# Graph network kernel: layer 0's first attribute and node loads issued in the setup, and a different order of VectorE's work in layer 0's steps

## The diff under test

The three buffers of attributes and the three of node rows, with their semaphores, are made before the setup, and SyncE issues their first loads (4.6 MB in 12 transfers) at the end of its list in the setup; in layer 0's block it issues only the later ones. VectorE's blanking of the weight tiles goes from ahead of layer 0's first step to step 9. In each step `one_hot` comes ahead of `add`.

```diff
--- before.py
+++ after.py
@@ -216,7 +216,22 @@
         nrm = sb("nrm", [R, ET])
         tmpA, tmpB = sb("tmpA", [P, MUL]), sb("tmpB", [P, MUL])
         mlp2_in = sb("mlp2_in", [P, 4 * MUL])
+        xs = [sb(f"xs{h}", [R, QD, TC, D]) for h in range(QS)]
+        ea = [sb(f"attr{h}", [R, G, D]) for h in range(EP)]
+        x_load = [sem(f"nodes_loaded{h}") for h in range(QS)]
+        e_load = [sem(f"attr_loaded{h}") for h in range(EP)]
         AHEAD0 = 2
+
+        def load_attributes(sp, i):
+            for lo, hi in split_rows():
+                sp.dma_start(ea[i % EP][lo:hi, :, :], ea_tiles[lo:hi, i * G:(i + 1) * G, :])\
+                    .then_inc(e_load[i % EP], 16)
+
+        def load_nodes(sp, q):
+            for lo, hi in split_rows():
+                sp.dma_start(xs[q % QS][lo:hi, :, :, :].rearrange("p a j d -> p (a j) d"),
+                             x_tiles[lo:hi, q * QD * TC:(q + 1) * QD * TC, :])\
+                    .then_inc(x_load[q % QS], 16)
 
         def gather_rows(pool, k):
             for j in range(TC):
@@ -281,6 +296,9 @@
                     load(next_i[0:ROWS - 1, 1, :], dst[1 + half:1 + E - R].rearrange("(e p) -> e p", p=R), s_next)
                     load(next_i[ROWS - 1:ROWS, 1, 0:R - 1], dst[1 + E - R:E].rearrange("(e p) -> e p", e=1), s_next)
                     load(eps_in[:, :], eps.rearrange("(a b) -> a b", a=1), s_load)
+                    for i in range(EP):
+                        load_attributes(sp, i)
+                        load_nodes(sp, i)
                 @block.gpsimd
                 def _(pool):
                     pool.memset(ident[:, :], 0.0).then_inc(s_pool, 1)
@@ -660,9 +678,7 @@
 
         with layer0:
             sb, pb, sem = own0
-            xs = [sb(f"xs{h}", [R, QD, TC, D]) for h in range(QS)]
             ax = sb("ax", [R, QD, TC, D])
-            ea = [sb(f"attr{h}", [R, G, D]) for h in range(EP)]
             ring = sb("message_ring", [R, RING + 1, D])
             hot = [sb(f"hot{b}", [R, G, R]) for b in range(3)]
             z = [sb(f"z{b}", [R, TC, D + 4]) for b in range(4)]
@@ -674,13 +690,11 @@
             p_gram = pb("p_gram")
             p_iota = pb("p_iota")
             i_placed = sem("iota_placed")
-            x_load = [sem(f"nodes_loaded{h}") for h in range(QS)]
             sums_load = sem("slow_sums_loaded")
             s_blank, s_load, s_wload = sem("tiles_blanked"), sem("norm_weights_loaded"), sem("weights_loaded")
             s_sqn, s_nrm = sem("norm_squared"), sem("norm_ready")
             s_embx = sem("exponent_ready")
             s_dve = sem("weights_dve_step")
-            e_load = [sem(f"attr_loaded{h}") for h in range(EP)]
             m_sum, m_ready = sem("messages_summed"), sem("messages_ready")
             o_ready, a_done = sem("one_hot_ready"), sem("messages_added")
             z_ready, z_used, t_copied = sem("z_ready"), sem("z_used"), sem("z_transpose_copied")
@@ -738,18 +752,15 @@
 
                         def attributes(i):
 
-                            wait_reuse(sp, m_sum, 2 * (i - EP) + 2)
-                            for lo, hi in split_rows():
-                                sp.dma_start(ea[i % EP][lo:hi, :, :], ea_tiles[lo:hi, i * G:(i + 1) * G, :])\
-                                    .then_inc(e_load[i % EP], 16)
+                            if i >= EP:
+                                sp.wait_ge(m_sum, 2 * (i - EP) + 2)
+                                load_attributes(sp, i)
 
                         def nodes(q):
 
-                            wait_reuse(sp, z_ready, (q - QS + 1) * QD)
-                            for lo, hi in split_rows():
-                                sp.dma_start(xs[q % QS][lo:hi, :, :, :].rearrange("p a j d -> p (a j) d"),
-                                             x_tiles[lo:hi, q * QD * TC:(q + 1) * QD * TC, :])\
-                                    .then_inc(x_load[q % QS], 16)
+                            if q >= QS:
+                                sp.wait_ge(z_ready, (q - QS + 1) * QD)
+                                load_nodes(sp, q)
 
                         def store(c):
                             k, _ = stored_slot(c)
@@ -876,8 +887,10 @@
 
                     def program(slow):
                         ch.n = 0
-                        blank_weights()
                         if slow:
+                            for h in range(EP):
+                                dve.wait_ge(e_load[h], 32)
+                            blank_weights()
                             direction_norms()
                             for g in range(EPAIRS // EMB_STEP):
                                 embedding_exponents(g)
@@ -888,6 +901,8 @@
                                     weights()
                             return
                         for a in range(NC + 6):
+                            if a == 9:
+                                blank_weights()
                             if a == 31:
                                 direction_norms()
                             if a == 33:
@@ -896,10 +911,10 @@
                                 weights()
                             if a % 2 and 37 <= a < 37 + 2 * (EPAIRS // EMB_STEP):
                                 embedding_exponents((a - 37) // 2)
+                            if 0 <= a - 4 < NC:
+                                one_hot(a - 4)
                             if a % 2 == 0 and a // 2 < EC:
                                 add(a // 2)
-                            if 0 <= a - 4 < NC:
-                                one_hot(a - 4)
                             if 0 <= a - 6 < NC:
                                 z_sum(a - 6, False)
 
```

## The program it belongs to

```python
# layer 0 (x: 50000x128, edge_attr_128: 25000x128, H = 256)
msg  = relu(h[src] + edge_attr)
aggr = segment_sum(msg, dst, num_segments=n)
z = (1.0 + eps) * h + aggr
z = relu(batchnorm(z @ W1, g1, b1))
z = relu(batchnorm(z @ W2, g2, b2))
x = layernorm(x + (z + h))
# layer 1: messages from an MLP of edge_weight and the direction of edge_attr_3,
# segment_sum over dst, output weights; then
x = layernorm(x + layer1(x, edge_attr_3, edge_weight, src, dst))
```

## Where the time went without the edit

| what | value |
|---|---|
| time, median of 3 | 1457.06 us (1448.08 to 1462.11) |
| profiled execution | 1464.93 us, span 1463.3 us |
| busy over the span | PE 80%, VectorE 80%, ScalarE 59%, GpSimd 53% |
| granted TensorE clock, mean | 0.9 of full |
| last VectorE instruction of the setup | starts at 22.68 us |
| first VectorE instruction of layer 0's block | starts at 29.17 us |
| first add of edge chunks 0 and 1 | 36.46 us, after 1.83 us of waiting for attributes |
| PE busy, 29 to 60 us, 60 to 100, 100 to 150, 150 to 200, 200 to 250 | 12.45, 40.00, 45.93, 42.52, 50.00 us |
| VectorE busy in the same stretches | 13.50, 27.04, 38.70, 47.26, 35.03 us |
| DMA share in the same stretches | 1.05, 0.86, 1.13, 0.95, 1.00 |
| two successive `moments` on PE | start at 301.45 and 304.52 us |

### Profiler output for the unedited kernel

The page is one execution under the profiler, slowest core; times in us unless marked ns, Lnnn a source line. Parts: engine busy times, 40 slices in busy tenths (PEclk is TensorE's granted clock), DMA queues, the critical chain, the costliest instruction groups (busy, mean ns, idle before and its releaser), DMA issues. The chain is left out here.

```text
span 1463.3 us, 27431 instructions
## 1 busy us (share of the span) xinstructions
PE 1173.9 (80%) x7693; PEld 1031.7 (71%) x7693; DVE 1172.2 (80%) x2556; ACT 858.3 (59%) x1707; POOL 781.9 (53%) x643
## 2 busy tenths in 40 slices
PE   3699899999699999994544444079999999999981
PEld 1699799999577777773433333058888888888871
DVE  4567977776499999995867667149999999999992
ACT  0222322222478888883567777433677777777755
POOL 5888888881245555551333333288866566566000
PEclk9999999999799999997656665579999999999996
DMA  3999999993344444424999998463566666666433
GB/s 87 178 203 248 234 217 235 227 241 106 112 127 133 141 133 140 140 98 125 275 303 305 301 301 278 123 98 66 124 145 141 142 142 142 142 142 142 117 98 100
DMA packets 266570, 247.09 MB, mean 169 GB/s; under 512 B 38082, under 2 KB 254194, under 8 KB 260194
## 3 DMA queue, kind: packets, MB, share of 16 engines
q1 hardware_dynamic: 166835, 147.86, 42.5%
q0 software_dynamic: 36000, 51.67, 14.2%
q10 hardware_dynamic: 63609, 46.01, 10.4%
HBM read 155.43 MB, written 89.60 MB: 167 GB/s over the span
## 5 line engine op out<-in xcount | busy, mean ns | idle before, releaser
L1469 POOL DMA_INDIRECT x1g<-x_after_layer,src_all x200 | 277.0, 1385 | 145.5 <-PE p_xt L1519 84.4
L1304 ACT ACTIVATE norm_o<-norm_u,norm_nb,norm_var 125x128 f32<-125x128 f32 x800 | 321.1, 481 | 13.9 <-DVE norm_nb L1294 10.5
L223 POOL DMA_INDIRECT xg<-in_x_dram,src_all x200 | 258.6, 1293 | 71.6 <-issue 70.1
L1560 PEld LDWEIGHTS p_agg<-message_ring,hot 125*125 125x125 f32 x1600 | 188.6, 190 | 36.5 <-issue 33.4
L1398 PE MATMUL p_r<-ident,r 128*125 128x128 f32 x400 | 93.6, 424 | 146.3 <-POOL r L1372 132.5
L921 PE MATMUL p_agg<-message_ring,hot 125*125 x1600 | 192.9, 274 | 17.3 <-DVE hot L858 17.3
L1560 PE MATMUL p_agg<-message_ring,hot 125*125 x1600 | 195.2, 278 | 8.5 <-DVE norm_u L1698 8.5
L921 PEld LDWEIGHTS p_agg<-message_ring,hot 125*125 125x125 f32 x1600 | 184.2, 189 | 17.6 <-issue 17.6
L1398 PEld LDWEIGHTS p_r<-ident,r 128*125 128x125 f32 x400 | 87.2, 306 | 152.9 <-issue 89.8
L1246 DVE BATCH_NORM_STATS2 norm_st<-norm_u 125x6 f32<-125x128 f32 x800 | 173.1, 279 | 4.4
L1095 POOL TENSOR_TENSOR zt_rest<-zt_in,zt_rounded 128x500 fp32r<-128x500 f32 x75 | 120.5, 1607 | 85.7 <-ACT zt_rounded L1136 85.7
(11 more groups left out here) (206 smaller groups left out, 2419.6 us busy)
## 6 DMA issues: line engine op xcount, KB each, us to landing
xs<-in_x_dram SPq DMA_DIRECT2D x25, 896.0 KB
x2s<-in_x_dram SPq DMA_DIRECT2D x25, 896.0 KB
x_after_layer<-norm_o POOLq DMA_DIRECT2D x25, 896.0 KB, 9.8
x3s<-x_after_layer SPq DMA_DIRECT2D x25, 896.0 KB
out_dram<-norm_o ACTq DMA_DIRECT2D x25, 896.0 KB
z_transposed<-zt SPq DMA_DIRECT2D x75, 250.0 KB, 7.3
zt_in<-z_transposed SPq DMA_DIRECT2D x75, 250.0 KB
z_transposed<-y ACTq DMA_DIRECT2D x75, 250.0 KB, 2.3
```

The lines of the kernel that those rows point to most:

```text
L223: pool.indirect_dma_start(out=xg[k % ES][:, j, :], out_offset=None, in_=x, in_offset=bass.IndirectOffsetOnAxis(ap=src_all[:, k * TC + j:k ...
L1304: ins = act.activation(self.o[h][:, b % QD, j, :], self.u[b][:, j, :], ACT.Identity, bias=self.nb[h][:, g:g + 1], scale=self.var[h][:, g:g ...
L1469: pool.indirect_dma_start(out=xg[k % ES][:, j, :], out_offset=None, in_=x1_dram, in_offset=bass.IndirectOffsetOnAxis(ap=src_all[:, k * TC ...
L1560: mm = pe.matmul(p_agg[c % 2][0:R, j * D:(j + 1) * D], hot[c % HOTS][:, 2 * j + k, :], ring[:, k:k + RING, :][:, bass.ds(at[j], 1), :] .re ...
```

## On the chip

Change in run time: +0.71%.

| | before | with the change |
|---|---|---|
| median of 20 runs each | 1457.24 us (1446.84 to 1467.29) | 1466.21 us (1460.51 to 1477.01) |
| span of the profiled execution | 1463.3 us | 1464.6 us |
| first VectorE instruction of layer 0's block | 29.17 us | 36.97 us |
| last transpose of layer 0 starts | 371.21 us | 377.80 us |
| first matmul of layer 1's MLP starts | 948.16 us | 948.21 us |

The ratio is 1.0071, 95% interval [1.0049, 1.0094]: 10.3 us slower, between 7.1 and 13.7 us. A ratio here is not the quotient of the two medians printed beside it, which for these runs is 1.0062, or 9.0 us. The two profiled executions differ by only 1.3 us, because the one of before was a long one and its stages behind layer 0 took 6.5 us more. The stages up to the end of layer 0, where the change acts, are therefore compared on their own.

A forecast was written before the change was run, and what follows sets the result against it. Layer 0 was taken as bounded by TensorE's idle start, then TensorE beside slightly slower gathers, then VectorE's once-only work from step 31. 1457 us less 4 in layer 0 plus 1 for setup gave 1454 us, range 1445 to 1463 us.

The forecast's parts named there:

- the length of SyncE's issue: In the setup: SyncE's issue of the moved loads takes 20 to 24 us from about 3 us, ending between 23 and 27 us.
- The charge: At the setup's end: barrier and later gathers may come up to 4 us later; 1 us was added to the time.
- the way to the other side: Setup stretched 5 us or more by SyncE and loaded queues, gathers winning nothing, time near 1461 us; no separate chance given.
- 4 us of gain inside layer 0: At layer 0's end: 4 us saved, from `z_sum` starting 2.1 us earlier and rows landing up to 3 us sooner.
- The start: Layer 0's start: VectorE about 3.6 us earlier, chunk 2 landing near 40 us, TensorE's steady work some 6 us earlier.
- this limit: In layer 0: GpSimd's gathers take about 6.3 us per edge chunk, slightly slower than TensorE's 6.14 us, and start no earlier.
- up to 3 us of faster landing at chunk 15: In layer 0 at chunk 15: `z_sum` could start up to 3 us earlier still if the gathered rows land sooner.
- The order of VectorE's steps: In layer 0's steps: the new order takes one one-hot, 1.2 us, out of the way of `z_sum`.

## Looking back

### Why the prediction was wrong

It said 1454 us, 3 us less than before; the change made the kernel 0.71% [0.49%, 0.94%] slower, 1466.21 us against 1457.24 us.

**The main cause.** SyncE issues the moved loads, 4.6 MB in twelve transfers, inside the setup, and these issues don't end until 31.5 us, where VectorE had ended the setup at 22.8 us. The barrier between setup and layer 0 waits for SyncE, so layer 0's block starts at 36.97 us instead of 29.17 us, 7.8 us later, and layer 0's last transpose starts 6.6 us later (377.80 against 371.21 us). Delaying the unchanged kernel's setup by 8.7 us with thirteen blankings of an unused tile moved that transpose by 8.4 us and the time by a ratio of 1.0061 [1.0028, 1.0095], no less than the change itself in the same comparison, 1.0041 [1.0017, 1.0066]. Leaving the node rows out of the setup and loading only the attributes there gave the old start of the block back (29.18 us) and a ratio of 0.9967 [0.9934, 1.0000].

**The first step that failed: the length of SyncE's issue.** The prediction added up 20 to 24 us from the issues in layer 0 and had SyncE end between 23 and 27 us. It was 28.5 us, from 3.01 to 31.51 us, above even the 25.7 us that its highest row would give (5.3 + 3 x 6.8). The rows that the sum took showed not only the size of the transfers but also the queue that they met: the issue of two attribute transfers took 0.90 us as the first and 7.73 us behind a quad of node rows, while the DMA share between 8 and 16 us rose from 0.56 to 1.07. Of the delay that it allowed, up to 4 us, it charged 1 us, and 7.8 us came. The charge itself fits the range: the block started 5.4 to 5.5 us behind SyncE's end in three traces with the same loads and gathers, so by an estimate from these (29.17 - 5.45 us) SyncE could end at 23.7 us at no cost, and an end at 25 us, the middle of 23 to 27, would cost 1.3 us. What failed is the end at 31.5 us. The step's mechanism, a setup held up by SyncE and later gathers, was written down, as the way to the other side, with 5 us or more of setup and a time near 1461 us; it was the size that was wrong.

**The second step that failed: 4 us of gain inside layer 0.** Counted from the block's start, layer 0's last transpose came at 342.0 us before and at 340.8 us with the change: 1.2 us were gained, not 4. The start did go as described: edge chunk 2, the third, was added 10.3 us behind the block's start instead of 16.2 us. Its rows landed 2.3 us behind their last issue (43.74 + 1.27 to 47.30 us) instead of 8.7 us (35.43 + 1.27 to 45.37 us), and the first aggregation came 11.6 us sooner from the block's start (6.9 instead of 18.5 us). But a gather takes about 1.57 us of GpSimd, four of them 6.3 us per edge chunk, and this pace is the same in all kernels: chunk 15 is added 96.4 to 98.9 us behind the block's start in every one whose third chunk is gathered there, early or late in its attributes, old order or new. With that third chunk gathered in the setup it was 91.7 us, though there the block started so much later (40.04 us) that layer 0 ended only 0.4 us before the change's. The prediction had named this limit and then added up to 3 us of faster landing at chunk 15; there, with the DMA share back at 1.07 from 100 to 150 us, the landing was as slow as before: the addition came 6.6 us behind the end of chunk 15's last gather (126.01 + 1.27 to 133.85 us) and 6.0 us before (118.32 + 1.27 to 125.60 us).

**The order of VectorE's steps.** It was to take 1.2 us out of the way. With it alone, all loads where they were, the first aggregation started 9.6 us earlier and the kernel took 1459.96 us against 1459.56 us, ratio 1.0008 [0.9972, 1.0043], so no gain is shown. TensorE started sooner and then waited for the same gathers: chunk 15 was added at 127.93 us, not earlier than the 125.60 us of before.

**A delay that stayed hidden.** The edge vectors' load, issued by ScalarE at 8.22 us behind the first quad, held TensorE's transposes until 24.61 us instead of 20.14 us. This was a real delay of 4.5 us, but a hidden one, as SyncE ended later. The Trainium skill, page "DMA: Bandwidth & Descriptors", section "Issuing engines are not separate DMA queues", says that transfers started by different engines run on the same 16 DMA engines and interleave. By that rule the loads of SyncE slow those of ScalarE, and the trace agrees with the 4.5 us.

**What stays open.** What exactly the barrier waits for on SyncE's side: in three traces with these loads the block starts 5.44 to 5.46 us behind the end of SyncE's last issue and 1.6 to 1.7 us behind the last packet of its loads (35.2 to 35.4 us). The first distance varies less, but no run parts the two, and both come from the moved loads. The two comparisons of the change with the kernel before, 1.0071 [1.0049, 1.0094] and 1.0041 [1.0017, 1.0066], overlap from 1.0049 to 1.0066, which is 7.1 to 9.6 us. Layer 0 shows 6.6 and 6.5 us of it in the two traces, both against the one trace of before. Whether the rest is more than the spread of the later stages isn't settled: the stage behind layer 0 took 290 us in some executions and 285 us in others, from the first rounding of the weights to the last product, also in kernels with the same code there. Nor did the loads in the setup with VectorE's old order, at 1.0018 [0.9980, 1.0057], show the full loss in time, though their trace shows it in layer 0 (last transpose at 378.63 us).

### What to carry to other kernels

Work moved ahead of a barrier is free only while the engine that issues it ends before what the barrier waits for anyway. The issue of a large load is itself work of that engine and lengthens with what stands in the queue, so move the share that fits: 1.5 MB of attributes fitted (7.6 us of issue), 4.6 MB did not (28.5 us). And before an early start is counted as gain, look for the stream that paces the steps behind it, here the gathers at 6.3 us per chunk: only a head start of that stream brought chunk 15 forward, by 5.2 us from the block's start, and it must not be bought with a later barrier.

### What was not expected of the hardware

- The issue time of the same two transfers on SyncE went from 0.90 to 7.73 us, with a quad of node rows ahead of them. In three more traces with these loads it was 5.37 to 6.16 us behind the first quad.
- With the change the granted clock was 0.50 (1.2 GHz) from 20.04 to 47.34 us, a stretch in which TensorE did the six transposes of the edge vectors, two small products and its first sixteen aggregation products, and stood idle between them. Before the clock fell, TensorE had been busy for 1.38 of the 4 us from 16 to 20 us. The sixteen products took 3.69 us, against 1.91 us for sixteen at 1.00 (2.4 GHz). In the kernel before, TensorE stood idle for 17.35 us ahead of its first aggregation at 47.64 us, and the rows up to there print 1.00 because the clock record begins only at 51.20 us. The pace of the products tells the clock: seven fell into 1 us ahead of the record's start and eleven into 1 us behind it, and with the change seven fell into 1 us at a recorded 0.50. So TensorE ran slowly at first in both kernels. The Trainium skill, page "TensorE: Matmul & The Clock Gate", part 1, has an idle array fall to the lower clock, and both traces agree. First two stretches of before, then one with the change:

```profile
49.60:50.60 1.00, 1.00 (x7) 1.00 (x7) 0.00 (x0) 0.00 (x0) 0.97 (x1) 1.00 1.23 223
51.20:52.20 1.00, 1.00 (x11) 1.00 (x11) 0.89 (x2) 0.16 (x1) 0.99 (x1) 1.00 1.26 199
44.80:45.80 1.00, 1.00 (x7) 1.00 (x6) 0.00 (x0) 0.00 (x0) 0.70 (x2) 0.50 0.82 235
```

- With the third chunk's gathers in the setup, the block's start came 1.8 us later than SyncE's end explains (40.04 - 32.73 us against 36.97 - 31.51 us), with every engine idle in the rows. The gathered rows may account for it. Their last packets came at 33.4 us there, 6.6 us ahead of the block's start. In the kernel before, with the new order alone and with the attributes alone in the setup they came at 23.1 us, each time 6.0 us ahead of it, although VectorE's end differed by 0.8 us. With the change they came at 26.6 us, too early to matter. No run tests this by itself.
